# Cross-attention with sparsemax and a mixture of experts: pairwise sums and a third row buffer in the routing, two heads per output bank, rows numbered by partition

### Which function is being tuned?

```python
def sparsemax(x):
    x = x - jnp.max(x, axis=-1, keepdims=True)
    zs = -jnp.sort(-x, axis=-1)
    rho = jnp.arange(1, x.shape[-1] + 1, dtype=x.dtype)
    cssv = jnp.cumsum(zs, axis=-1) - 1.0
    k = jnp.maximum(jnp.sum(zs > cssv / rho, axis=-1, keepdims=True), 1)
    tau = jnp.take_along_axis(cssv, k - 1, axis=-1) / k.astype(x.dtype)
    return jnp.clip(x - tau, 0.0)

# x (16, 512, 256), ctx (16, 1601, 256); 16 heads of 16; 8 experts of 256, two for each row
qh, kh, vh = split_heads(layernorm(x) @ Wq + bq), split_heads(ctx @ Wk + bk), split_heads(ctx @ Wv + bv)
attn = sparsemax(einsum('bhqd,bhkd->bhqk', qh, kh) * 16 ** -0.5)
x = x + tanh(g_xattn[0]) * (merge_heads(einsum('bhqk,bhkd->bhqd', attn, vh)) @ Wo + bo)
n = layernorm(x).reshape(T, 256)
top_p, top_e = top_k(softmax(n @ router_w), 2)
# for each row and each of its two experts e, with its probability p:
#   y += p * (gelu(n @ w_in[e] + b_in[e]) @ w_out[e] + b_out[e])
x = x + tanh(g_ffn[0]) * y.reshape(x.shape)
```

### Which lines change?

- In the attention, two neighbouring heads accumulate in the same PSUM bank. A chunk of values (16 columns) lies in SBUF between two chunks of zeros, and the matmul takes 32 columns: values and zeros for the first head, zeros and values for the second. ScalarE copies the bank out once for two heads, and a store has 32 partitions. The loads of the values now write chunks of 64 bytes with gaps of 64 bytes.
- In the routing, VectorE adds the four partial results in pairs, and TensorE multiplies two sums with Wo in place of four parts. The buffers of normalized rows and of their places are three deep in place of two.
- Row number 4 * p + t of a batch lies in partition p, tile t, in place of row 128 * t + p, in the loads of x, in the names of the rows, in the fetches of the combine and in the store of the output.

```diff
 # attention: what is loaded, multiplied and copied out
-        v_st = sb("v", [P, U, KCHUNKS, HEAD_DIM])
+        v_st = sb("v", [P, U, 2 * KCHUNKS + 1, HEAD_DIM])
...
-                sp.dma_start(v_st[:, u, 0:KCHUNKS - 1], v_heads[i][:, 0:KCHUNKS - 1]).then_inc(loaded[u], 16)
-                sp.dma_start(v_st[0:LAST_KEYS, u, KCHUNKS - 1:], v_heads[i][0:LAST_KEYS, KCHUNKS - 1:]).then_inc(loaded[u], 16)
+                own = v_st[:, u, 1::2]
+                sp.dma_start(own[:, 0:KCHUNKS - 1], v_heads[i][:, 0:KCHUNKS - 1]).then_inc(loaded[u], 16)
+                sp.dma_start(own[0:LAST_KEYS, KCHUNKS - 1:], v_heads[i][0:LAST_KEYS, KCHUNKS - 1:]).then_inc(loaded[u], 16)
-            def store(i, u):
-                sp.wait_ge(out_copied, i + 1)
+            def store(i, pair, slot):
+                sp.wait_ge(out_copied, pair + 1)
                 for s in range(4):
-                    sp.dma_start(o_parts[s, bass.ds(i * HEAD_DIM, HEAD_DIM)], o_sb[32 * s:32 * s + HEAD_DIM, u % 2]).then_inc(out_stored[u % 2], 16)
+                    sp.dma_start(o_parts[s, bass.ds((i - 1) * HEAD_DIM, 2 * HEAD_DIM)], o_sb[32 * s:32 * s + 2 * HEAD_DIM, slot]).then_inc(out_stored[slot], 16)
...
-            def multiply(i, k, u, t_place):
+            def multiply(i, k, u, t_place, pairs):
+                first = u % 2 == 0
                 pe.wait_ge(piece_used, t_place + 1)
-                if k == 0:
-                    pe.wait_ge(out_copied, i)
+                if k == 0 and first:
+                    pe.wait_ge(out_copied, pairs)
                 for c in T_PIECES[k]:
                     rows = P if c < KCHUNKS - 1 else LAST_KEYS
                     at = 32 * (c % 4)
-                    mm = nc.tensor.matmul(out_ps[at:at + HEAD_DIM], v_st[0:rows, u, c], attn[0:rows, k, (c % 2) * BANK:(c % 2 + 1) * BANK],
-                                          start=c < 4, stop=c >= KCHUNKS - 4)
+                    left = 2 * c + 1 if first else 2 * c
+                    beside = v_st[0:rows, u, left:left + 2].rearrange("p a b -> p (a b)")
+                    mm = nc.tensor.matmul(out_ps[at:at + 2 * HEAD_DIM], beside, attn[0:rows, k, (c % 2) * BANK:(c % 2 + 1) * BANK],
+                                          start=first and c < 4, stop=not first and c >= KCHUNKS - 4, skip_group_check=True)
...
-                        if (kind, n) == ("t", 0) and has(i, LAG + 1):
-                            copy_out(i, u)
+                        if (kind, m) == ("t", 0) and has(i, LAG + 1) and done % 2:
+                            copy_out(i, pair, done // 2 % 2)
...
-            nc.vector.memset(out_ps[:], 0.0).then_inc(setup, 1)
+            nc.vector.memset(v_st[:, :, 0::2], 0.0).then_inc(setup, 1)
 # experts program: routing
+    DEPTH = 3
-        rows = sb("rows", [P, 2, NK, TILES, DIM + 1])
+        rows = sb("rows", [P, DEPTH, NK, TILES, DIM + 1])
-        place_i = sb("place_i", [P, 2, TILES, NK], I32)
+        place_i = sb("place_i", [P, DEPTH, TILES, NK], I32)
-        scattered = sems("scattered", 2)
+        scattered = sems("scattered", DEPTH)
+        paired = sem("paired")
...
             def project(b):
-                pe.wait_ge(o_loaded[u], 64 * (b // 2 + 1))
+                pe.wait_ge(paired, b + 1)
                 pe.wait_ge(x2_done, b)
                 for t in range(TILES):
-                    for s in range(4):
+                    for s in (0, 2):
                         for a in range(HALVES):
                             mm = nc.tensor.matmul(o_ps[:, t * DIM:(t + 1) * DIM], o_s[:, u, a, s, t * P:(t + 1) * P], wo_s[:, a],
...
             def bias(b):
                 u = b % 2
                 dve.wait_ge(x_loaded[u], 16 * (b // 2 + 1))
+                dve.wait_ge(o_loaded[u], 64 * (b // 2 + 1))
+                V.tensor_tensor(o_s[:, u, :, 0:4:2], o_s[:, u, :, 0:4:2], o_s[:, u, :, 1:4:2], ALU.add).then_inc(paired, 1)
...
             def norm(b):
-                u = b % 2
+                u = b % DEPTH
...
-                if b >= 2:
-                    dve.wait_ge(scattered[u], 16 * TILES * NK * (b // 2))
+                if b >= DEPTH:
+                    dve.wait_ge(scattered[u], 16 * TILES * NK * (b // DEPTH))
 # rows numbered by partition: loads of x (both programs), fetches of ys, store of out, names
-                sp.dma_start(x2[:, b], x[b].rearrange("(t p) d -> p t d", p=P)).then_inc(x_loaded[u], 16)
+                sp.dma_start(x2[:, b], x[b].rearrange("(p t) d -> p t d", p=P)).then_inc(x_loaded[u], 16)
-                    sp.dma_start(yy(b % 2)[:, k], ys[bass.ds(k * BATCH * QUERIES + b * QUERIES, QUERIES)].rearrange("(t p) d -> p t d", p=P)).then_inc(yy_loaded[b % 2], 16)
+                    sp.dma_start(yy(b % 2)[:, k], ys[bass.ds(k * BATCH * QUERIES + b * QUERIES, QUERIES)].rearrange("(p t) d -> p t d", p=P)).then_inc(yy_loaded[b % 2], 16)
-                sp.dma_start(out[b].rearrange("(t p) d -> p t d", p=P), res(b % 2)).then_inc(stored[b % 2], 16)
+                sp.dma_start(out[b].rearrange("(p t) d -> p t d", p=P), res(b % 2)).then_inc(stored[b % 2], 16)
-            G.iota(name_i[:], pattern=[[BATCH * QUERIES, NK], [P, TILES]], base=0, channel_multiplier=1).then_inc(consts_made, 1)
+            G.iota(name_i[:], pattern=[[BATCH * QUERIES, NK], [1, TILES]], base=0, channel_multiplier=TILES).then_inc(consts_made, 1)
```

More of the change, by code:

```diff
@@ L159, in load @@
                     sp.sem_inc(passed_sp, 1)
-                sp.dma_start(xt[:, u], x[b].rearrange("(t p) d -> p t d", p=P)).then_inc(x_loaded[u], 16)
+                sp.dma_start(xt[:, u], x[b].rearrange("(p t) d -> p t d", p=P)).then_inc(x_loaded[u], 16)
                 sp.dma_start(ct[:, u], ctx_t[b].rearrange("(a p) n -> p a n", p=P)).then_inc(ctx_loaded[u], 16)
@@ L486, in attend_program @@
         chain = sem("chain")
-        passed, passed_pool = sem("passed"), sem("passed_pool")
+        passed, passed_pool, passed_sp = sem("passed"), sem("passed_pool"), sem("passed_sp")
         general = sem("general")
@@ L501, in load @@
                         sp.dma_start(st[n * HEAD_DIM:(n + 1) * HEAD_DIM, u], run[s, bass.ds(i * HEAD_DIM, HEAD_DIM)]).then_inc(loaded[u], 16)
-                sp.dma_start(v_st[:, u, 0:KCHUNKS - 1], v_heads[i][:, 0:KCHUNKS - 1]).then_inc(loaded[u], 16)
-                sp.dma_start(v_st[0:LAST_KEYS, u, KCHUNKS - 1:], v_heads[i][0:LAST_KEYS, KCHUNKS - 1:]).then_inc(loaded[u], 16)
-            def store(i, u):
-                sp.wait_ge(out_copied, i + 1)
+                own = v_st[:, u, 1::2]
[3 more added lines that the diff above has]
+                sp.wait_ge(out_copied, pair + 1)
+                sp.sem_inc(passed_sp, 1)
                 for s in range(4):
-                    sp.dma_start(o_parts[s, bass.ds(i * HEAD_DIM, HEAD_DIM)], o_sb[32 * s:32 * s + HEAD_DIM, u % 2]).then_inc(out_stored[u % 2], 16)
+                    sp.dma_start(o_parts[s, bass.ds((i - 1) * HEAD_DIM, 2 * HEAD_DIM)], o_sb[32 * s:32 * s + 2 * HEAD_DIM, slot]).then_inc(out_stored[slot], 16)
             for i in range(U):
                 load(i, i)
[L512 to L515, removed]
+            with sp.Fori(0, N // LONG - 1) as g:
+                for n in range(LONG):
+                    i = g * LONG + n
+                    if n % 2:
+                        store(i, g * (LONG // 2) + n // 2, n // 2 % 2)
                     sp.wait_ge(products, NT * (i + 1))
-                    load(i + U, u)
-            for i in range((N // U - 1) * U, N):
+                    sp.sem_inc(passed_sp, 1)
+                    load(i + U, n % U)
+            for i in range((N // LONG - 1) * LONG, N):
                 if i + U < N:
@@ L522, in _ @@
                     load(i + U, i % U)
-                store(i, i % U)
+                if i % 2:
+                    store(i, i // 2, i // 2 % 2)
             for slot_stored in out_stored:
-                sp.wait_ge(slot_stored, 64 * N // 2)
+                sp.wait_ge(slot_stored, 64 * N // 4)
         @block.tensor
@@ L560, in turn_tau, with step @@
                 mm.then_inc(tau_turned, 1)
-            def step(i, u, g):
+            def step(i, u, g, pairs):
                 do_s, do_t = has(i, 0), has(i, LAG)
@@ L573, in step @@
                     p = next(p for o in groups(has(i, 1), has(i, LAG + 1)) for kd, n, p in o if (kd, n) == ("t", last))
-                    multiply(i - LAG - 1, last, (ut - 1) % U, before_prev(i) + p)
+                    multiply(i - LAG - 1, last, (ut - 1) % U, before_prev(i) + p, None)
                 for part, own in enumerate(order):
@@ L601, in step @@
                             if kd == "t":
-                                multiply(i - LAG, n, ut, before(i) + p)
+                                multiply(i - LAG, n, ut, before(i) + p, pairs)
                     if part == 2 and has(i, 2):
@@ L605, in _ @@
             for i in range(LONG):
-                step(i, i % U, i // U)
+                step(i, i % U, i // U, (i - LAG) // 2)
```

(54 more changed lines are left out.)

### Where does the old version spend its time?

One profiled execution on the slowest core, in us unless ns is written; L12 is line 12 of the kernel. 1 busy time (PEld: TensorE's weight loads), 2 busy tenths in 40 slices (PEclk: granted clock), 3 DMA queues, 4 the chain that ended last, 5 costly groups with the idle time before them and its releaser, 6 DMA issues. The chain is left out here.

```text
span 6961.2 us, 167719 instructions
## 1 busy us (share of the span) xinstructions
PE 5170.4 (74%) x20066; PEld 1708.2 (25%) x20067; DVE 5982.4 (86%) x50050; ACT 5612.5 (81%) x12612; POOL 2477.8 (36%) x10299
## 2 busy tenths in 40 slices
PE   8985776776777777776777777776777767779794
PEld 5551111111111111111111111111111111168573
DVE  5558999999999999999999999999999999935445
ACT  3327998998999999998999999999999999922231
POOL 2222333333333333333333333333333333323431
PEclk9996666676676666667666666766776776689897
DMA  5761111111111111111111111111111111054235
GB/s 197 239 203 49 31 31 29 33 32 28 32 33 31 31 31 31 31 30 28 31 31 30 32 32 31 31 31 30 32 32 33 32 32 34 22 191 174 90 100 189
DMA packets 370146, 416.60 MB, mean 60 GB/s; under 512 B 118688, under 2 KB 286240, under 8 KB 368672
## 3 DMA queue, kind: packets, MB, share of 16 engines
q1 hardware_dynamic: 355872, 370.61, 18.9%
q0 software_dynamic: 13056, 35.74, 1.4%
HBM read 249.13 MB, written 156.88 MB: 58 GB/s over the span
## 5 line engine op out<-in xcount | busy, mean ns | idle before, releaser
L872 DVE MAX8 a_cand<-a_scores 128x8 f32<-128x42 f32 (+1 forms) x38912 | 4389.0, 194 | 176.7 <-issue 132.9
L625 ACT ACTIVATE a_junk_act<-a_cand,a_ntau 128x304 f32<-128x304 f32 (+1 forms) x3840 | 1934.9, 523 | 143.3 <-POOL a_ntau L949 50.3
L595 PE MATMUL a_ring<-a_q,a_k 99*128 99x512 bf16 (+1 forms) x3328 | 1464.4, 553 | 765.6 <-ACT a_scores L660 490.0
L540 PE MATMUL a_out<-a_attn,a_v 128*16 128x512 f32 (+1 forms) x6656 | 1415.6, 792 | 505.3 <-ACT a_attn L664 505.3
L660 ACT COPY a_scores<-a_ring 128x1024 f32<-128x1024 f32 (+1 forms) x2048 | 1613.5, 832 | 151.9 <-PE a_ring L591 85.6
L664 ACT ACTIVATE a_attn<-a_ring 128x1024 f32<-128x1024 f32 (+1 forms) x1792 | 1656.3, 977 | 2.8 <-PE a_ring L595 2.4
L591 PE MATMUL a_ring<-a_k,a_q 96*128 96x512 bf16 (+1 forms) x4096 | 1345.6, 456 | 87.9 <-DVE a_ident L685 33.0
L625 ACT ACTIVATION_READ_ACCUMULATOR a_junk_act<-a_cand,a_ntau 128x1 f32 x3840 | 803.6, 209 | 0.0
L591 PEld LDWEIGHTS a_ring<-a_k,a_q 96*128 96x128 bf16 x4096 | 384.5, 117 | 1471.4 <-ACT a_attn L664 692.0
L595 PEld LDWEIGHTS a_ring<-a_q,a_k 99*128 99x128 bf16 (+1 forms) x3328 | 287.5, 118 | 1597.0 <-ACT a_scores L660 863.9
L540 PEld LDWEIGHTS a_out<-a_attn,a_v 128*16 128x16 f32 (+1 forms) x6656 | 136.4, 100 | 1184.4 <-ACT a_attn L664 713.1
(11 more groups left out here) (227 smaller groups left out, 6414.5 us busy)
## 6 DMA issues: line engine op xcount, KB each, us to landing
a_k<-k_parts SPq DMA_DIRECT2D x1536, 50.0 KB
k_parts<-p_ks SPq DMA_DIRECT2D x48, 800.5 KB, 7.2
o_parts<-a_o SPq DMA_DIRECT2D x1024, 32.0 KB, 1.6
e_o<-o_parts SPq DMA_DIRECT2D x64, 512.0 KB, 6.5
p_ctx<-in_ctx_t SPq DMA_DIRECT2D x16, 1601.0 KB, 8.3
v_heads<-p_v SPq DMA_DIRECT2D x16, 1536.0 KB
a_q<-q_parts SPq DMA_DIRECT2D x1536, 16.0 KB
a_v<-v_heads SPq DMA_DIRECT2D x256, 96.0 KB
```

Of the source, the lines that this page charges most:

```text
L540: mm = nc.tensor.matmul(out_ps[at:at + HEAD_DIM], v_st[0:rows, u, c], attn[0:rows, k, (c % 2) * BANK:(c % 2 + 1) * BANK], start=c < 4, sto ...
L595: mm = nc.tensor.matmul(at[0:rows, m * BANK:(m + 1) * BANK], k_st[0:SCORE_ROWS + TAU_ROWS, ut, c * P:c * P + rows], q_st[0:SCORE_ROWS + TA ...
L625: ins = nc.scalar.activation(into[:, t].rearrange("p (a b) -> p a b", b=CHUNKS), cand[:, u % SLOTS, t, 0:w], ACT.Relu, bias=ntau[:, u % 2, ...
L872: ins = V.max(cand[:, u % SLOTS, t, :, c], scores[:, u % SLOTS, t, lo:hi])
```

### What were the times without the change?

| what | value |
|---|---|
| time, median of 3 (lowest to highest) | 6964.34 us (6961.25 to 6969.25) |
| the profiled execution: its own time, its span | 6963.19 us, 6961.2 us |
| busy in the span: PE, DVE, ACT, POOL | 5170.4, 5982.4, 5612.5, 2477.8 us |
| 3000 to 3300 us (attention): busy PE, DVE, ACT; granted clock; DMA share | 212.12, 282.82, 274.49 us; 0.68; 0.13 |
| 6180 to 6500 us (routing, then the first experts): busy PE, DVE, POOL; granted clock; DMA share, GB/s | 264.12, 168.30, 131.65 us; 0.87; 0.44, 156 |
| 100 to 500 us (projections): DMA share, GB/s | 0.67, 224 |
| hardware DMA queue, whole span: packets, MB, share of 16 engines | 355872, 370.61, 18.9% |
| scatters of rows in 6100 to 6460 us: count, POOL busy each | 110, 962 ns |

### Did it help?

Run time went down by 1.1%.

The kernel after takes 6890.22 us (median of 4, 6886.64 to 6892.54) beside 6966.8 us of the kernel before (median of 4, 6961.25 to 6971.32): ratio 0.989, 95% interval 0.9873 to 0.9907. That is 76.6 us less. The profiled execution spans 6884.8 us, against 6961.2 us.

A forecast was written before the change was run, and what follows sets the result against it. The prediction took VectorE to bound the routing and the attention. From 6964 us it took off 80 us (routing), 15 us (combine) and 10 us (attention), giving 6859 us; it predicted 6860 us, range 6815 to 6905 us.

The forecast's parts named there:

- the wait for the scatter: Routing: VectorE stood 91.2 us until an earlier scatter freed the row buffer; with three buffers this wait was to go.
- the wait for the product: Routing: VectorE waited 51.0 us for the product with Wo; with the product halved, most of this was to go.
- The routing's sum: Routing: less waiting -142 us, added sums +39 us, so -103 us at best; -80 us after new waits and clock.
- the pairwise sums: Routing: VectorE adds 2048 elements more a batch, 2.4 us each time, 39 us in all.
- the new wait for partial results: Routing: loads must keep up with about 16 us a batch in place of 22; takes back some gain, not sized separately.
- the lower clock: Routing: a possibly lower TensorE clock would take back some of the gain; not sized separately.
- The 23 us: Routing: taken off for new waits for partial results and a possibly lower TensorE clock, from -103 to -80 us.
- VectorE is the engine around which the batches turn.: Routing: VectorE was taken as the pacing engine, with waits of 91.2 us and 51.0 us in the 360 us shown.
- The period of 22 us before: Routing: a batch was taken to last 22 us before the change and about 16 us after.
- The combine, predicted -15 us.: Combine: VectorE waits 36.4 us for ys; rows of 4 KB in place of 1 KB were to save 15 us.
- The attention, predicted -10 us, at most -29 us.: Attention: VectorE-bound; halving ScalarE's output copies saves at most 29 us over 5500 us, likely 10 us.
- The way to a slower kernel, 64-byte pieces of the values.: Attention: some 360,000 packets more at 59 ns; late loads could lose 150 us, about 7010 us; slower by over 0.2%: 0.04.

### Why the direction was right and the gain about a quarter smaller than forecast

**The cause of the gain.** The kernel became 76.6 us faster (6966.8 to 6890.22 us, ratio 0.989, 0.9873 to 0.9907), and it is the routing: with its two changes together and nothing else, the kernel took 6894.68 us, 71.9 us less than before. From the load of the first batch to the last scatter of rows that stage took 359.8 us before and 286.6 us after. The cause is that two loops were shortened at once that were nearly equally long: VectorE's over the scatter (18.8 us a batch) and TensorE's over the product with Wo (18.2 us a batch at a granted clock of 1.00 and 19.9 us at 0.91, 19.4 us on average). The period was the longer of the two in each batch, 19.7 us on average, and fell to 14.9 us. Each half of the change shortens one of them. Three row buffers alone took 6953.4 us, 13.1 us less; the wait for the scatter vanished, and the wait for the product grew from 51.0 to 136.9 us. Pairwise sums alone took 6981.55 us, 15.0 us more, since the sum (2.3 us a batch) went into the loop over the scatter: about 21 us a batch. The effects of the halves add up to -13.1 + 15.0 = +1.9 us, and together they gave -71.9 us.

**The routing's sum, predicted -103 us at best and -80 us with what is taken back.** The direction and the wait for the scatter were right, and the sum slightly too large. Measured by the rows of the profile: the wait for the scatter -91.2 us, the wait for the product -21.7 us, the pairwise sums +36.7 us (39 us forecast), the new wait for partial results +9.0 us, together -67.2 us up to the last product, and 73.2 us up to the last scatter. The term that was mis-sized is the wait for the product: it was to vanish for the most part and went only from 51.0 to 29.3 us. Of those 51.0 us, 39.7 us had lain before the first three products, where the pipeline fills, and there 17.3 us remained; before the other thirteen it was 11.3 us and became 12.0 us. So the halved product did not fit under VectorE's other stages, as the prediction had it. VectorE makes the pairwise sum of a batch after it has taken in the product before, which the prediction did not reckon with, and TensorE starts only then: 5.7 us after the end of its last product. The other part is the lower clock, which the prediction had named as possible. TensorE's granted clock was 0.93 in 160 us of the routing before and 0.85 in 160 us of it after, and the 32 matmuls of a batch took 9.3 us on average (148.9 us for 16), not the 7.7 us that half of the old product would take. In the same stretch TensorE's busy time had fallen from 150.24 to 134.05 of the 160 us, and between the two levels of the clock, 1.2 and 2.4 GHz, more time went by at the lower. With the pairwise sums alone TensorE was busy for 182.4 of 252.6 us, and its granted clock was 0.70. That the lower busy share brought the lower clock fits these rows and wasn't tested by itself. The 23 us that the prediction took off for such things had no sum behind them, so that -80 us came within 7 us of the 73.2 us is partly luck.

**"VectorE is the engine around which the batches turn."** Half of the truth. TensorE had a loop about as long, the longer one in 8 of 12 batches, and the prediction reckoned with the waits of VectorE's rows one by one, as if the wait for the scatter could be taken out by itself. It came to the right sum because the change takes both; for either half alone the same reasoning would have said up to 91 us of gain for the third buffer, where 13.1 us were measured. The period of 22 us before was also read too long: 19.6 us, from the first to the last batch.

**The combine, predicted -15 us.** This step failed. The wait for the experts' results, which are fetched back here, fell from 36.4 to 33.1 us and the combine from 79.0 to 76.7 us (four other kernels with the old numbering had 78.8 to 83.0 us, so the gain is 2 to 6 us); the new row numbering alone took 6960.9 us beside 6965.8 us, ratio 0.9994 (0.9984 to 1.0004). Rows four times as long made the transfers cheaper (the queue's busy share went from 94.6% to 84.9%), but the fetch's landing went from 5.8 to 5.3 us only. By the traces the pace is set by the loop from one use of one of the two buffers over its fetch to the next; no run with a third buffer tested that. The Trainium skill, "DMA: Bandwidth & Descriptors", section "Anatomy of one DMA — SWDGE (gpsimd) path", says of the software path that a DMA has a fixed cost of about 2 us that doesn't depend on the size, mostly the wait until the last byte is confirmed. The fetches here are on the hardware path, so this isn't a test of its figure; what was measured is that rows four times as long bring 0.5 us of 5.8 us.

**The attention, predicted -10 us, at most -29 us.** The reading that VectorE bounds it was right, and it left nothing to gain: the attention's part alone took 6967.42 us, ratio 1.0 (0.9991 to 1.001). ScalarE lost 75.6 us of copies in this stage and waited 46.3 us more before it clips, nearly all of it for TensorE. The 29 us came from 2.1 us of waiting in a stretch of 400 us, taken over the whole stage; in the whole trace these waits were 35.2 us before (18 of them) and 31.4 us after (16), so even they stayed.

**The way to a slower kernel, 64-byte pieces of the values.** It did not come. The packets of the hardware queue went from 355,872 to 677,408, and the traces show no engine waiting for the loads; in 3000 to 3300 us the queue's share went from 12.2% to 15.6%. The price of 59 ns for each, taken from the queue's mean, was far too high (below).

The sum predicted was -105 us, measured -76.6 us: by the stages of these two traces 7 us of the difference in the routing, 13 in the combine and 10 in the attention, give or take the few microseconds by which executions differ. The time was inside the range.

### What carries over to other kernels?

In a software pipeline over several engines, write down each closed loop with its length (a buffer from its writing over its release to the next writing, an engine's own work in a batch) before pricing a change: the period is the longest, and taking out a wait is only worth the excess of its loop over the second longest. Look at several batches, as a loop can change its length with the clock. Draw the loops of the changed kernel too: here a new one arose, through the pairwise sum. Where two loops are equally long, test their changes together, because each by itself may show nothing, or a loss. In this combine larger transfers helped only as far as they shortened the time to landing; a lower busy share of the queue is no time won.

### What did the runs show of the hardware?

- TensorE's granted clock showed in the length of a batch: with three row buffers alone, 64 matmuls took 14.06 us in a batch with a granted clock of 1.00 and 15.75 us in one with 0.91.
- Small pieces are much cheaper than the queue's mean packet. In 600 to 6000 us the hardware queue had 182,766 packets and a share of 12.4% (the kernel before) to 13.1% (row numbering alone), and with the pieces of 64 bytes 525,294 packets and 15.5% to 15.6%, with the same bytes. The difference of 2.4% to 3.2% of 16 engines over 5400 us, spread over 342,528 packets more, is 6 to 8 ns for each added packet, where the mean over all packets of the kernel before is 59 ns. Even if a 64-byte piece cost no more than 6 ns, 16 engines would move at most about 170 GB/s in such pieces, an estimate from these shares, against the 305 GB/s of the combine; so a stage bound by transfers would lose by them. The Trainium skill, "DMA: Bandwidth & Descriptors", section "Specifications", asks for at least 512 B for the full rate, and this estimate agrees with it.
- Eight scatters of 128 rows occupy GpSimd for 9.8 us (0.96 us each and 0.30 us between two of them), and the buffer came free 12.0 us after the places were written, 6316.52 to 6328.51 us.
- VectorE's records in the attention were a little longer in the profile of the kernel after (MAX8 202 ns on average, 194 ns before) at the same pace. The attention's part alone showed 196 ns and the row numbering alone a median of 194 ns, so neither explains it by itself; it stays open, and no difference in time was seen with it.
